# Writing out several periods in each turn of the period loops of a graph-convolution kernel

### Which function is being tuned?

```python
N, D, B, L, NNZ, LAYERS, W_K = 12500, 128, 1024, 50, 200000, 2, 12.0
def spmm(h):
    return segment_sum(adj_val[:, None] * h[adj_col], adj_row, num_segments=N)
h = acc = E
for _ in range(LAYERS):
    h = l2norm(spmm(h))
    acc = acc + h
graph_item_embs = acc / (LAYERS + 1)
hidden = graph_item_embs[items]
seq_hidden = take_along_axis(hidden, alias_inputs[..., None], axis=1)
mask = (inputs != 0)[..., None]
hs = sum(seq_hidden * mask, axis=1) / sum(mask, axis=1)
nh = tanh(concatenate([flip(pos_emb), seq_hidden], -1) @ w1)
nh = sigmoid(nh @ glu1_w.T + glu1_b + (hs @ glu2_w.T)[:, None, :])
beta = nh @ w2 * mask
select = W_K * l2norm(sum(beta * seq_hidden, axis=1))
scores = select @ l2norm(graph_item_embs).T
```

### What does the change do?

The loops over periods 1 to 16 take four periods in each turn on TensorE and ScalarE in both layers, and on VectorE in layer 1. On VectorE in layer 2 the loop over periods 1 to 10 takes five in each turn, and that over 11 to 16 takes three. A wait of VectorE for its own semaphore at the start of a period of layer 1 goes away.

```diff
+    UNROLL = 4
+    REST_UNROLL = (PERIODS - 2 - CPERIODS) // 2
+    assert (PERIODS - 2) % UNROLL == 0 and CPERIODS % CSTEPS == 0 and 2 * REST_UNROLL == PERIODS - 2 - CPERIODS
...
                 period(layer, 0, first=True)
-                with pe.Fori(1, PERIODS - 1) as i:
-                    period(layer, i)
+                with pe.Fori(0, (PERIODS - 2) // UNROLL) as i:
+                    for x in range(1, 1 + UNROLL):
+                        period(layer, i * UNROLL + x)
                 period(layer, PERIODS - 1, final=True)
...
-                with act.Fori(1, PERIODS - 1) as i:
-                    period(layer, i)
+                with act.Fori(0, (PERIODS - 2) // UNROLL) as i:
+                    for x in range(1, 1 + UNROLL):
+                        period(layer, i * UNROLL + x)
...
             def period(layer, i, first=False, final=False, item_base=None):
                 if not first:
-                    if layer == 0:
-                        dve.wait_ge(sorted_groups, i + 1)
                     ready = ready_quads(dve, i)
...
-                    with dve.Fori(1, PERIODS - 1) as i:
-                        period(layer, i)
+                    with dve.Fori(0, (PERIODS - 2) // UNROLL) as i:
+                        for x in range(1, 1 + UNROLL):
+                            period(layer, i * UNROLL + x)
...
-                    with dve.Fori(1, 1 + CPERIODS) as i:
-                        period(layer, i, item_base=c0)
+                    with dve.Fori(0, CPERIODS // CSTEPS) as i:
+                        for x in range(1, 1 + CSTEPS):
+                            period(layer, i * CSTEPS + x, item_base=c0)
...
-                    with dve.Fori(1 + CPERIODS, PERIODS - 1) as i:
-                        period(layer, i)
+                    with dve.Fori(0, 2) as i:
+                        for x in range(1 + CPERIODS, 1 + CPERIODS + REST_UNROLL):
+                            period(layer, i * REST_UNROLL + x)
```

### Where does the old version spend its time?

One profiled execution on the slowest core, in us unless ns is written; L12 is line 12 of the kernel. 1 busy time (PEld: TensorE's weight loads), 2 busy tenths in 40 slices (PEclk: granted clock), 3 DMA queues, 4 the chain that ended last, 5 costly groups with the idle time before them and its releaser, 6 DMA issues.

```text
span 3363.8 us, 104672 instructions
## 1 busy us (share of the span) xinstructions
PE 2730.2 (81%) x36959; PEld 2310.6 (69%) x36960; DVE 2173.9 (65%) x7090; ACT 1657.8 (49%) x3593; POOL 2061.1 (61%) x2040
## 2 busy tenths in 40 slices
PE   5888888888888888896888888888888888935667
PEld 4777777777777777784677777777777777724334
DVE  5787777777777777773466666666655555634545
ACT  1454545455444455452365555555555555622444
POOL 6776666566656566663776665665665656627750
PEclk7899999899988899997798999999999999965778
DMA  7321111111111111114222222222222222239995
GB/s 134 62 55 43 45 43 48 42 45 47 44 42 46 42 45 48 44 49 122 54 66 63 56 56 59 58 56 62 60 58 56 57 61 60 59 56 96 140 156 192
DMA packets 201799, 220.92 MB, mean 66 GB/s; under 512 B 103896, under 2 KB 155186, under 8 KB 201234
## 3 DMA queue, kind: packets, MB, share of 16 engines
q0 software_dynamic: 68224, 146.21, 21.5%
q1 hardware_dynamic: 133010, 67.11, 7.2%
HBM read 168.30 MB, written 44.87 MB: 63 GB/s over the span
## 4 chain that ended last, share of the span: by engine, by line
PE 46%; DVE 16%; issue 15%; POOL 9%; ACT 6%; DVEq 4%; DMA 3%; SPq 0%; POOLq 0%; ACTq 0%
PE py L723 15%; PE win L735 7%; PE win L702 7%; POOL arena L620 6%; PE py L735 6%; DVE stages L1330 5%; PE pt L764 4%; ACT arena L1023 3%; DVE arena L1308 3%; POOL gnat L620 3%; PE pm L712 2%; DVE temps L1372 2%; PE py L702 1%; DMA gnat<-gm_scratch,cidx 1%; DVEq L1330 1%
## 5 line engine op out<-in xcount | busy, mean ns | idle before, releaser
L620 POOL DMA_INDIRECT arena<-in_L_rec_E,idx_ring x916 | 987.5, 1078 | 534.1 <-ACT idx_ring L1003 269.2
L620 POOL DMA_INDIRECT arena<-h_scratch,idx_ring x916 | 880.0, 961 | 531.3 <-issue 306.8
L1330 DVE TENSOR_SCALAR stages<-arena,stages 128x128 f32<-128x128 f32 x2700 | 774.5, 362 | 496.6 <-PE py L735 245.4
L723 PE MATMUL py<-gnat,arena 128*32 128x128 f32 x21600 | 780.4, 284 | 85.5 <-ACT arena L1023 68.0
L723 PEld LDWEIGHTS py<-gnat,arena 128*32 128x32 f32 x21600 | 566.6, 113 | 195.2 <-ACT arena L1023 130.8
L1010 ACT ACTIVATE arena<-pm,stages 128x512 f16<-128x512 f32 (+1 forms) x756 | 485.0, 642 | 325.0 <-PE pm L712 289.6
L1308 DVE TENSOR_SCALAR arena<-arena 128x128 f32<-128x128 f32 x1840 | 497.7, 355 | 194.9 <-issue 130.0
L702 PE MATMUL win<-arena 128*128 128x128 f32 (+1 forms) x3088 | 462.5, 307 | 172.1 <-issue 112.2
L735 PE MATMUL win<-stages 128*128 128x128 f32 x3600 | 551.6, 295 | 58.4 <-DVE stages L1330 58.3
L1017 ACT COPY stages<-py 128x512 f32<-128x512 f32 (+1 forms) x756 | 408.6, 541 | 324.9 <-PE py L723 251.0
L735 PEld LDWEIGHTS win<-stages 128*128 128x128 f32 x3600 | 454.1, 196 | 165.0 <-DVE stages L1330 98.9
(11 more groups left out here) (213 smaller groups left out, 2296.9 us busy)
## 6 DMA issues: line engine op xcount, KB each, us to landing
scores<-stages SPq DMA_DIRECT2D x24, 768.0 KB, 21.4
arena<-in_L_rec_E,idx_ring POOLq DMA_INDIRECT x916
arena<-h_scratch,idx_ring POOLq DMA_INDIRECT x916
gm_scratch<-temps SPq DMA_DIRECT2D x48, 256.0 KB, 2.4
h_scratch<-temps SPq DMA_DIRECT2D x24, 256.0 KB
small<-in_L_rec_E SPq DMA_DIRECT2D x24, 256.0 KB
scores<-arena SPq DMA_DIRECT2D x8, 768.0 KB, 3.3
arena<-gm_scratch,cidx POOLq DMA_INDIRECT x100, 12.0
```

Source lines behind the costliest of these rows:

```text
L620: nc.gpsimd.indirect_dma_start(dst, None, src, bass.IndirectOffsetOnAxis(ap=index, axis=0)).then_inc(s, 16)
L723: last = mm(brow_ps[at, c * D:(c + 1) * D], oh[:, c * P + j * TILE:c * P + (j + 1) * TILE], gnat_b[:, min(b % CH * LANES + j, BLK - 1), :] ...
L1330: v.tensor_scalar(bsel[:, u % 2, c, :], iota, brow[:, at], bval[:, at], ALU.is_equal, ALU.mult).then_inc(bsel_ready, 1)
```

### How fast was the old version?

| | before |
|---|---|
| time, median of 3 | 3388.57 us (3384.68 to 3390.84) |
| profiled execution, its own time | 3365.72 us |
| its span | 3363.8 us |
| TensorE matmul busy | 2730.2 us (81%) |
| TensorE weight load busy | 2310.6 us (69%) |
| VectorE busy | 2173.9 us (65%) |
| ScalarE busy | 1657.8 us (49%) |
| GpSimd busy | 2061.1 us (61%) |
| mean granted TensorE clock | 0.892 |
| chain that ended last | PE 46%, DVE 16%, issue 15%, POOL 9%, ACT 6%, DVEq 4%, DMA 3% |

### What was predicted before the run?

TensorE was taken to set the pace. Stops of 88 us and quicker restart of 15 us, less 8 us for VectorE's remaining jumps and 5 us for other waits, gave 90 us net: 3298 us, range 3262 to 3332.

### Did it help?

The edit saved 4.1% of the run time.

The changed kernel took 3248.31 us in the median (3245.26 to 3265.46), against 3389.7 us (3384.68 to 3401.74) for the kernel before beside it. The ratio is 0.9588, with a 95% interval of 0.9546 to 0.963: 4.1% faster, or some 141 us. The execution whose trace is shown took 3249.4 us, and that of before 3365.72, so the two traces differ by 116.4 us of span (3363.8 to 3247.4).

The account below looks back on a forecast made before the run.

Parts of the forecast that it names:

- the stops at the starts of periods: TensorE and VectorE at each loop turn: the jump back costs 3.2 and 4.2 us on TensorE, about 4 us on VectorE.
- TensorE's stops at 88 us in sum: TensorE, both layers: 12 jumps go in each, saving 38 us in layer 1 and 50 us in layer 2.
- the 8 us that it took off for VectorE's remaining jumps: VectorE in layer 2: two jumps stay at periods of its own, costing up to 8 us.
- the 5 us for other waits: Allowance of 5 us for waits on other engines that come up in place of the stops.
- The strongest way to the other side: Loop periods: register work or stops in longer code add 2 us in each of 32, about 3450 us; slower 0.06.
- the quicker restart: TensorE's first matmuls behind a removed stop: 1 to 1.5 us gained in layer 2, a little in layer 1, say 15 us.

### Why the kernel became faster, and why by more than was predicted

The prediction was 3298 us (3262 to 3332), a gain of 90 us. The kernel took 3248 us, against 3390 before, a gain of 141 us (134 in a second timing).

**The cause.** TensorE's sequencer stopped for a median of 3.5 us at each of 30 jumps back to a loop's head, and the change leaves 6 of them. With TensorE's loops alone put back to one period a turn, the kernel took 3360 us, and 112 to 118 us of a gain of 134 to 141 us were gone. With VectorE's loops alone put back it took 3285 us (36 to 42 us lost), and with ScalarE's alone 3243 us (no loss that can be measured). TensorE's jumps alone thus made up three quarters and more of the price. The losses of the single runs add up to more than the gain. That fits stops that overlap: at each of the 30 period starts of the kernel before, VectorE's loop branch came within 3 us of TensorE's.

The DMA records of the trace of before show what a jump waits for. At each of TensorE's 30 jumps back, one 16 KB packet of the queue for instructions (q8) starts 0.9 to 1.6 us after the branch begins and ends at 1.9 to 2.5 us, and the branch ends 1.4 to 1.5 us behind it. Where the branch falls through, no such packet starts within 3 us. With TensorE's loops put back, all 30 jumps show the same packet. The Trainium skill, Runtime: NRT & Kernel Launch, section Instruction fetch mechanics, says that a taken branch to a place outside what the sequencer holds has to wait until a DMA has fetched the target. These packets and TensorE's stops agree with it; ScalarE's jumps, some 0.3 us, don't show it.

**Where the stop was seen, and that it goes with the jump: right.** The prediction took the stops at the starts of periods for the price of the jump, and not for that of the register load beside it, because the last period, which follows the loop in straight code, began with no gap. It put TensorE's stops at 88 us in sum. They fell from 112.2 to 34.4 us, by 77.8 us: the 12 starts of layer 2 without a jump keep gaps of 0.4 to 0.7 us, 7.5 us in sum, and the 6 jumps that remain are mostly longer than before. With the 8 us that it took off for VectorE's remaining jumps and the 5 us for other waits, it had 75 us less waiting; TensorE's idle time fell by 70.6 us.

**The register work of the new expressions: no cost to speak of.** The strongest way to the other side was 2 us of register work more in each period. The gaps of 0.4 to 0.7 us at starts without a jump compare with 0.45 us in the kernel before where its loop of layer 2 is left, and layer 1 has none. Periods of layer 1 without a jump took 75.7 us at their quickest, where those of before took 77.9 to 85.7 us within the loop.

**The slow matmuls: right in kind, wrong in size.** This is the step that failed. The prediction counted 15 us for the quicker restart, taken from the first 16 matmuls behind a stop in layer 2, and gave layer 1 only a little. TensorE's busy time fell by 45.8 us for the same matmuls (47.3 in a second execution). The term fell short in two places. The first 16 matmuls at the starts of the periods, added up, took 9.1 us less in layer 1 and 18.3 us less in layer 2, 27.4 us in all. Over the whole of the two layers TensorE's busy time fell by 48.3 us (39.6 in the second execution, 29.5 of it at the starts), so 10 to 21 us lay elsewhere in the periods, where the sum had nothing. The sum also had no gain from VectorE's jumps, which it counted only as a cost of 8 us for those that remain. With VectorE's loops alone put back, TensorE's busy time rose by 17.4 us, of which no more than 1 to 3 us lay in the first 16 matmuls of the periods, and its idle time by 13.6 us.

One period of layer 1 (the eleventh) shows slow matmuls away from its start. Before and after, by stretches with the same 212 matmuls:

```profile
943.20:968.20 25.00, 21.52 (x212) 19.01 (x212) 16.46 (x54) 6.14 (x11) 11.69 (x11) 0.66 0.16 43
```

```profile
913.90:932.27 18.37, 15.84 (x212) 14.36 (x212) 15.00 (x49) 6.04 (x11) 12.29 (x11) 0.91 0.20 52
```

The granted clock, the third figure from the end, is 0.66 and then 0.91. This is the middle of the period, where TensorE waits some 3 us for VectorE's sort in both kernels. Its timeline before:

```profile
945.53 0.19 PE L759 MATMUL pt<-marks,stages 128*128 128x3 f16 x1 [3.15 <-DVE marks L1386]
945.81 3.78 PE L702 MATMUL py<-arena 128*128 128x128 f32 x16
...
953.53 2.61 PE L764 MATMUL pt<-small,temps 128*128 128x50 f32 x16 [1.06 <-DVE small L1396]
...
957.93 2.08 PE L735 MATMUL win<-stages 128*128 128x128 f32 x8
```

And after:

```profile
914.75 0.18 PE L762 MATMUL pt<-marks,stages 128*128 128x3 f16 x1 [3.04 <-DVE marks L1391]
915.03 3.68 PE L705 MATMUL py<-arena 128*128 128x128 f32 x16
...
922.32 1.99 PE L767 MATMUL pt<-small,temps 128*128 128x50 f32 x16 [1.58 <-DVE small L1401]
...
925.25 1.16 PE L738 MATMUL win<-stages 128*128 128x128 f32 x8
```

Behind the same wait, TensorE before fell to the lower level, 1.2 GHz, twice and was there for 17 of 20 us (8 matmuls in 2.08 us), and after the change it was back at 2.4 GHz within 4 us (8 matmuls in 1.16 us). So stops at the start of a period (TensorE's and VectorE's) and slow matmuls half a period later went together here; by which way the one leads to the other isn't shown, and it isn't the same in each period. That a stop by itself slows the matmuls right behind it is shown: with TensorE held for 2.6 to 4.3 us by register readings, and no jump, at the 24 starts that had lost theirs, busy time rose by 29.5 us, and the first 16 matmuls of the periods alone took 28.5 us more.

The Trainium skill, TensorE: Matmul & The Clock Gate, section HAM oscillation — how this bites in real kernels, describes matmuls that restart at the lower clock after each wait. The trace of before agrees with it in layer 2, where the first 16 matmuls took 3.4 to 3.8 us behind every jump and 2.02 us where the loop is left, and only in part in layer 1, where they took 2.05 to 3.7 us behind stops of 3.0 to 3.6 us.

**The rest of the difference.** The traces differ by 116 us and the medians by 134 to 141. The trace of before, from which the sum was made, was one of its quicker executions (3365.72 us at a mean granted clock of 0.892). In 12 others the time went with the clock: 3360.94 us at 0.896 and 3393.01 us at 0.885. So the price of the slow matmuls was probably larger in the median of before than in the trace that was read; there is no trace of a slower execution to show it. The predicted gain was read from this quick execution and taken off the median of before, 3388.57 us, which lies 23 us above it.

### What carries over to other kernels?

A stop that is put down to "issue", comes once in each turn of a loop and is missing where the loop is left was here the price of the jump back. Multiply it by the turns that writing out removes, and look first at the engine that sets the pace, but don't put the others at nothing: VectorE's jumps were worth 36 to 42 us. For TensorE, add what the matmuls take at the lower clock, and read that from busy time and granted clock over whole periods, not from the first matmuls behind the stop: here it was 46 us beside 78 us of stops.

### What did the runs show of the hardware that had not been expected?

- ScalarE's jump back cost about 0.3 us, and its branch 53 ns, in the same loop in which TensorE's branch took 3.5 us and VectorE's sequencer stopped for 2.7 to 3.9 us behind its own. With a turn of four periods five of ScalarE's six jumps were as short, and one took 2.6 us. Why isn't settled.
- The jumps that remain on TensorE are longer in layer 2: 4.2 to 5.5 us of idle time at three starts, against 3.8 to 4.6 us before.
- Five more register readings on TensorE's sequencer at the start of a period stopped TensorE for 2.6 to 4.3 us; one at a time before later groups of the same period they cost nothing that can be measured.
